# Tripled queries and block-diagonal keys placed by DMA instead of by select matmuls, copies and masks

## What was changed

The rows of `w_qkv` for queries and keys are permuted when their transposes are copied out of PSUM, so that channel c of group g is partition 4c + g of the split tiles. DMAs then copy the split tiles straight into place: per batch 12 for the keys (three parts, four heads of a group; each 32 partitions x 1 KB, written in pieces of 64 keys, 256 B, to eight partitions) and 3 for the queries (each 128 partitions x 2 KB to 32 partitions). For batch 0 SyncE issues eight of the key DMAs and ScalarE the other four and the queries'; for batches 1 to 3 SyncE issues all 15. `Kb`'s zeros are set once by VectorE and GpSimd. The tiles `sel` and `Ks`, the select matmuls, their copies (`q_rows`, `k_rows`), the masks (`k_blocks`) and 0.5 MB of constants are gone. The key projection goes ahead of the query projection, and `values(0)` and `x_T(1)` ahead of all scores of batch 0. The loads of `w2` and `down` are issued behind the transfers of batch 1.

```diff
...
@@ -228,6 +224,29 @@
         def wait_weighted(engine, m):
             name, value = weighted(m)
             engine.wait_ge(S[name], value)
+
+        def place_keys(queue, b, parts):
+
+            if b == 0:
+                queue.wait_ge(S["kz_d"], 1)
+                queue.wait_ge(S["kz_p"], 1)
+            if b == 1:
+                queue.wait_ge(S["kz_p"], 2)
+            for j in parts:
+                queue.wait_ge(S["kl" if j == 1 else "kh"], b + 1)
+                part = kcl if j == 1 else kch
+                for i in range(HG):
+                    to = 32 * j + HD * i
+                    queue.dma_start(Kb[to:to + HD, b % 2, :, :, i].bitcast(F32),
+                                    part[32 * i:32 * i + 32].bitcast(F32)).then_inc(S["kmv"], 16)
+
+        def place_queries(queue, b):
+
+            for j in range(3):
+                queue.wait_ge(S["ql" if j == 2 else "qh"], b + 1)
+                part = qcl if j == 2 else qch
+                queue.dma_start(Qs[32 * j:32 * j + 32, b % 2].bitcast(F32),
+                                part[:].bitcast(F32)).then_inc(S["qmv"], 16)
         block = ctx.enter_context(nc.Block())
@@ -243,13 +262,20 @@
             sp.dma_start(rwn[:, 0:E], router_w).then_inc(S["ld_rw"], 16)
             sp.dma_start(rwn[:, E:E + 1], gate_w).then_inc(S["ld_rw"], 16)
             sp.dma_start(gun[:], gate_up.rearrange("d (c f) -> d c f", c=2)).then_inc(S["ld_gu"], 16)
+            place_keys(sp, 0, (0, 2))
             sp.dma_start(w1n[:], w1.rearrange("e d f -> d e f")).then_inc(S["ld_w1"], 16)
-            sp.dma_start(w2n[:], w2.rearrange("e f d -> f e d")).then_inc(S["ld_w2"], 16)
-            sp.dma_start(dwn[:], down).then_inc(S["ld_dwn"], 16)
             sp.wait_ge(S["kones"], 1)
             for u in range(2):
                 for s in range(NT):
                     sp.dma_start(Kb[MROW:P, u, :, s].bitcast(F32), kone[MROW:P].bitcast(F32)).then_inc(kdma, 16)
+            for b in range(1, B):
+                if b >= 2:
+                    sp.wait_ge(S["s2"], 8 * (b - 1))
+                place_keys(sp, b, (0, 2, 1))
+                place_queries(sp, b)
+                if b == 1:
+                    sp.dma_start(w2n[:], w2.rearrange("e f d -> f e d")).then_inc(S["ld_w2"], 16)
+                    sp.dma_start(dwn[:], down).then_inc(S["ld_dwn"], 16)
             for b in range(B - 1):
                 sp.wait_ge(S["f2"], NT * (b + 1))
                 sp.dma_start(out_v[b], FO[:, b % 2]).then_inc(stored[b], 16)
@@ -267,25 +293,11 @@
             nc.gpsimd.memset(base[:, :, 0:E], math.e).then_inc(S["base_set"], 1)
             nc.gpsimd.memset(base[:, :, E:E + 1], 1 / math.e).then_inc(S["base_set"], 1)
             nc.gpsimd.memset(rwn[:, E + 1:RC], 0.0).then_inc(S["rwz"], 1)
-            nc.gpsimd.memset(Mq[:].bitcast(F32), 0.0).then_inc(S["mzero"], 1)
+            nc.gpsimd.memset(Kb[0:MROW, 0, G - 1].bitcast(F32), 0.0).then_inc(S["kz_p"], 1)
             def w_low(lo, full, hi, hs_, n, signal):
                 pool.wait_ge(hs_, n)
                 nc.gpsimd.tensor_tensor(lo, full, hi.bitcast(F32), ALU.subtract).then_inc(signal, 1)
-
-            def k_blocks(b):
-
-                pool.wait_ge(S["ld_cst"], 16)
-                pool.wait_ge(S["ks"], 2 * b + 2)
-                if b >= 2:
-                    pool.wait_ge(S["s2"], 8 * (b - 1))
-                shape = [MROW, NT, HG, KEYS]
-                for g in (2, 3):
-                    rows_ = Ks[0:MROW, g].bitcast(F32).rearrange("p (s k) -> p s k", s=NT)
-                    nc.gpsimd.tensor_tensor(
-                        Kb[0:MROW, b % 2, g], rows_.unsqueeze(2).to_broadcast(shape),
-                        cst[0:MROW, C_HM:C_HM + HG].unsqueeze(1).unsqueeze(3).to_broadcast(shape),
-                        ALU.mult).then_inc(S["kb_p"], 1)
             def key_columns(b):
@@ -314,10 +326,10 @@
             powers(0, 0)
             powers(0, 1)
             key_columns(0)
-            k_blocks(0)
+            nc.gpsimd.memset(Kb[0:MROW, 1].bitcast(F32), 0.0).then_inc(S["kz_p"], 1)
             powers(0, 2)
+            nc.gpsimd.memset(Mq[:].bitcast(F32), 0.0).then_inc(S["mzero"], 1)
             key_columns(1)
-            k_blocks(1)
             powers(0, 3)
             w_low(rwl[:], rwn[:], rwh[:], S["rwhs"], 1, S["rwls"])
             w_low(gul[:], gun[:], guh[:], S["guhs"], 1, S["guls"])
...
@@ -394,42 +404,16 @@
                 pe.wait_ge(S["xh"], 3 * (b + 1))
                 pe.wait_ge(S["xl"], 3 * (b + 1))
                 if b == 0:
-                    pe.wait_ge(S["wTh"], 1)
-                    pe.wait_ge(S["wTl"], 1)
+                    pe.wait_ge(S["wTh"], 2)
+                    pe.wait_ge(S["wTl"], 2)
                 else:
                     pe.wait_ge(S["vb"], 2 * b)
+                split3(PA[:, 0:KB], wqkvh[:, 1], wqkvl[:, 1], xTh[:, 0:T:2], xTl[:, 0:T:2]).then_inc(S["kc"], 1)
                 split3(PBk[:], wqkvh[:, 0], wqkvl[:, 0], xTh[:], xTl[:]).then_inc(S["qc"], 1)
-                split3(PA[:, 0:KB], wqkvh[:, 1], wqkvl[:, 1], xTh[:, 0:T:2], xTl[:, 0:T:2]).then_inc(S["kc"], 1)
-
-            def select_k(b):
-
-                if b == 0:
-                    pe.wait_ge(S["selr"], 1)
-                pe.wait_ge(S["kh"], b + 1)
-                pe.wait_ge(S["kl"], b + 1)
-                for half in range(2):
-                    if half == 1:
-                        pe.wait_ge(S["qh"], b + 1)
-                        pe.wait_ge(S["ql"], b + 1)
-                    for g in (0, 1):
-                        o = (PA, PBk)[half][0:MROW, g * KB:(g + 1) * KB]
-                        mm(o, sel[:, 2 * half + g, 4:7], kch[:], start=True, stop=False)
-                        i = mm(o, sel[:, 2 * half + g, 5:8], kcl[:], start=False, stop=True)
-                    i.then_inc(S["ks_ps"], 1)
-
-            def select_q(b, g):
-
-                if g < 2:
-                    pe.wait_ge(S["ks"], 2 * b + g + 1)
-                else:
-                    pe.wait_ge(S["qs_a"], 3 * b + g - 1)
-                o = (PA, PBk)[g % 2][0:MROW, :]
-                mm(o, sel[:, g, 0:3], qch[:], start=True, stop=False)
-                mm(o, sel[:, g, 2:5], qcl[:], start=False, stop=True).then_inc(S["qs_ps"], 1)
             def values(b):
-                pe.wait_ge(S["qs_d"], b + 1)
+                pe.wait_ge(S["ql"], b + 1)
                 pe.wait_ge(S["xk"], 2 * b + 2)
                 for s in range(NT):
                     o = PBk[:, s * P:(s + 1) * P]
@@ -442,13 +426,9 @@
                 for half in halves:
                     n = (b * NT + s) * 2 + half
-                    if half == 0:
-                        pe.wait_ge(S["qs_a"], 3 * b + 2)
-                        pe.wait_ge(S["kb_d"], HG * (b + 1))
-                    else:
-                        pe.wait_ge(S["qs_a"], 3 * b + 3)
-                        pe.wait_ge(S["qs_d"], b + 1)
-                        pe.wait_ge(S["kb_p"], 2 * (b + 1))
+                    if s == 0 and half == halves[0]:
+                        pe.wait_ge(S["kmv"], 16 * 3 * HG * (b + 1))
+                        pe.wait_ge(S["qmv"], 16 * 3 * (b + 1))
                     if n >= 2:
                         pe.wait_ge(S["mx"], n - 1)
                     for j in range(2):
...
@@ -561,27 +541,18 @@
             x_T(0)
             warm_up(1)
             qkv(0)
-            select_k(0)
-            for g in range(G):
-                select_q(0, g)
-            scores_q(0, 0, (0,))
+            x_T(1)
             values(0)
-            scores_q(0, 0, (1,))
-            x_T(1)
+            scores_q(0, 0)
             scores_q(0, 1)
             qkv(1)
             scores_q(0, 2)
-            select_k(1)
             scores_q(0, 3)
             for i in range(B - 1):
                 p1 = i + 2 < B
-                select_q(i + 1, 0)
                 max_T(i)
-                select_q(i + 1, 1)
                 if i >= 1:
                     output_T(i - 1)
-                select_q(i + 1, 2)
-                select_q(i + 1, 3)
                 scores_k(i, 0)
                 scores_q(i + 1, 0)
                 if i >= 1:
...
@@ -783,14 +752,14 @@
                     A(Qs[MROW:P, b % 2, g], PC[MROW:P, 0:T], ACT.Copy).then_inc(S["mev_a"], 1)
             def qk_high(b):
+                act.wait_ge(S["kc"], b + 1)
+                if b >= 1:
+                    act.wait_ge(S["kmv"], 16 * 3 * HG * b)
+                A(kch[:], PA[:, 0:KB], ACT.Copy).then_inc(S["kh"], 1)
                 act.wait_ge(S["qc"], b + 1)
                 if b >= 1:
-                    act.wait_ge(S["qs_ps"], G * b)
+                    act.wait_ge(S["qmv"], 16 * 3 * b)
                 A(qch[:], PBk[:], ACT.Copy, scale=QSCALE).then_inc(S["qh"], 1)
-                act.wait_ge(S["kc"], b + 1)
-                if b >= 1:
-                    act.wait_ge(S["ks_ps"], 2 * b)
-                A(kch[:], PA[:, 0:KB], ACT.Copy).then_inc(S["kh"], 1)
             def o_copy(b):
```

(93 more changed lines are left out.)

## What the kernel has to compute

```python
x = x + layernorm(attn(layernorm(x)))
x = x + layernorm(ffn(layernorm(x)))

# attn: qkv = x @ w_qkv.T, split into q, k, v of 16 heads of 8
qh, kh, vh = q[:, :, perm], k[:, :, perm], v[:, :, perm]     # perm: rows of 23 tokens, every other one reversed
kd, vd = kh[..., ::2, :], vh[..., ::2, :]                     # within segments of 128
attn = softmax(einsum('bhsqd,bhskd->bhsqk', qh * scale, kd))
o = einsum('bhsqk,bhskd->bhsqd', attn, vd) -> (B, M, D) @ w_out.T

# ffn: softmax router, top 2 of 8 experts; h = silu(x @ w1[e]); y = h @ w2[e]
routed + sigmoid(x @ gate_w) * (silu(gate) * up) @ down
```

## The kernel as it stood

| | |
|---|---|
| time, median of 3 | 203.04 us (202.86 to 205.32) |
| the profiled execution | 203.04 us, its span 201.3 us |
| busy: PE, DVE, ACT, POOL | 164.5, 143.2, 114.3, 63.6 us |
| granted clock of TensorE, mean | 0.872 |
| chain that ended last | PE 60%, DVE 24%, issue 6%, ACT 4%, DMA 3% |
| DMA | 5.51 MB in 8898 packets |
| masks on DVE (L1090) | 16, 914 ns each, 13.7 us; 6% of the chain |
| masks on POOL (L285) | 8, 1934 ns each, 15.3 us |
| windows 20 to 50 us | granted clock 0.50 |
| windows 100 to 180 us | granted clock 1.00 |

### Its profile

How to read it: one execution, slowest core, us unless ns; L and a number is a source line. 1 busy time by engine, 2 the same in 40 slices (tenths; PEclk the granted TensorE clock), 3 DMA queues, 4 the chain that set the end, 5 groups by cost and what they waited for, 6 DMA issues and landing times.

```text
span 201.3 us, 3645 instructions
## 1 busy us (share of the span) xinstructions
PE 164.5 (82%) x1180; PEld 136.9 (68%) x1180; DVE 143.2 (71%) x506; ACT 114.3 (57%) x273; POOL 63.6 (32%) x54
## 2 busy tenths in 40 slices
PE   7564789499995279973999699999999999999940
PEld 2341677378883169851898488877999789979940
DVE  1579559943129945899468778778599994596793
ACT  2558045556634335666465686699167837667812
POOL 2438221900204700435001202202893408722211
PEclk9999555555579759999799999999999999999996
DMA  6995000000000000000000000000000010010011
GB/s 173 310 233 125 0 2 5 0 0 0 0 3 0 0 0 3 0 0 0 3 0 5 2 0 0 3 3 0 2 3 0 2 52 3 2 54 0 3 52 52
DMA packets 8898, 5.51 MB, mean 27 GB/s; under 512 B 688, under 2 KB 8752, under 8 KB 8880
## 3 DMA queue, kind: packets, MB, share of 16 engines
q1 hardware_dynamic: 8208, 4.95, 9.4%
q10 hardware_dynamic: 672, 0.33, 0.6%
HBM read 3.18 MB, written 1.05 MB: 21 GB/s over the span
## 4 chain that ended last, share of the span: by engine, by line
PE 60%; DVE 24%; issue 6%; ACT 4%; DMA 3%; SPq 1%; POOLq 0%; POOL 0%; ACTq 0%; DVEq 0%
PE bank L661 14%; PE bank L479 7%; DVE Kb L1090 6%; PE bank L389 5%; PE bank L391 5%; PE bank L390 5%; PE bank L456 4%; DVE negm L1113 4%; PE bank L496 3%; DMA wout_n<-in_L_attn_w_out 3%; PE bank L529 2%; DVE X L1261 2%; PE bank L515 2%; DVE ST L1052 1%; PE bank L385 1%
## 5 line engine op out<-in xcount | busy, mean ns | idle before, releaser
L312 POOL TENSOR_TENSOR RS<-VE,nhalf 128x4 f32<-128x4 f32 x15 | 15.1, 1010 | 68.2 <-DVE VE L1057 68.2
L1113 DVE TENSOR_REDUCE negm<-bank 128x8 f32<-128x512 f32 x32 | 20.7, 685 | 14.7 <-PE bank L456 14.6
L1261 DVE SCALAR_TENSOR_TENSOR X<-bank,CW,X 128x128 f32<-128x128 f32 x80 | 22.5, 343 | 7.8 <-PE bank L661 7.7
L661 PEld LDWEIGHTS bank<-w2n,Pr 128*128 128x128 f32 x192 | 25.0, 191 | 2.0
L846 ACT ACTIVATE Pr<-bank 128x512 f32<-128x512 f32 x32 | 18.2, 599 | 14.0 <-PE bank L479 13.8
L661 PE MATMUL bank<-w2n,Pr 128*128 128x128 f32 x192 | 25.2, 275 | 0.0
L955 ACT ACTIVATE Pr<-bank 128x512 f32<-128x512 f32 x27 | 16.3, 604 | 11.9 <-PE bank L391 11.8
L285 POOL TENSOR_TENSOR Kb<-Ks,cst 96x1024 fp32r<-96x1024 f32 x8 | 15.3, 1934 | 20.1 <-ACT Ks L817 18.2
L479 PE MATMUL bank<-Qs,Kb 128*128 128x128 f32 x128 | 20.6, 306 | 0.1
L479 PEld LDWEIGHTS bank<-Qs,Kb 128*128 128x128 f32 x128 | 19.6, 225 | 1.5 <-issue 0.7
L456 PE MATMUL bank<-Kb,Qs 96*128 96x256 f32 x64 | 15.0, 365 | 2.5 <-DVE Kb L1090 2.5
(11 more groups left out here) (145 smaller groups left out, 392.0 us busy)
## 6 DMA issues: line engine op xcount, KB each, us to landing
Kb<-kone SPq DMA_DIRECT2D x8, 128.0 KB, 2.5
X<-in_L_attn_x SPq DMA_DIRECT2D x3, 256.0 KB, 6.3
out<-XN SPq DMA_DIRECT2D x3, 256.0 KB, 2.3
cst<-in_consts SPq DMA_DIRECT2D x1, 543.0 KB, 6.1
w1n<-in_L_ffn_w SPq DMA_DIRECT2D x1, 512.0 KB, 6.4
w2n<-in_L_ffn_w SPq DMA_DIRECT2D x1, 512.0 KB, 7.4
X<-in_L_attn_x ACTq DMA_DIRECT2D x1, 256.0 KB, 4.1
out<-XN SPq DMA_DIRECT2D x2, 128.0 KB, 1.8
```

Of the source, the lines that this page charges most:

```text
L661: i = mm(ps[output_bank(n, s)][:, s * P:(s + 1) * P], lhs[:, s * P:(s + 1) * P], w, start=True, stop=True)
L1113: V.tensor_reduce(negm[:, b % 2, s, 8 * half:8 * half + 8], bank(S1[n % 2], 8, KEYS), AX.X, ALU.max, negate=True).then_inc(S["mx"], 1)
L1261: V.scalar_tensor_tensor(out=acc[:, b, t], in0=ps[output_bank(n)][:, t * P:(t + 1) * P], scalar=CW[:, b, t, k:k + 1], in1=acc[:, b, t], op ...
```

## Expected

The handover from projection to first scores was taken to bound the attention stage, at 15 x 0.6 + 2 = about 11 us. Gains of 13 us less 2 us for TensorE's clock gave 203 - 11 = 192 us, range 186 to 200.

## Measured

The kernel now needs 9.2% more time.

The changed kernel takes 225.62 us in the median of 12 runs (220.62 to 233.68), the kernel before 205.07 us beside it (201.59 to 211.51). The ratio is 1.092, 95% interval 1.078 to 1.105: slower by 9%, where 192 us had been forecast. The ratio compares, for each kernel, only the runs within 1.5% of its fastest; the medians of all runs lie 20.5 us apart. The profiled execution took 223.0 us with a span of 220.9 us. The changed kernel's runs spread over 13 us. TensorE's mean granted clock spreads with them, from 0.749 in the slowest to 0.804 in the fastest, though not in order throughout (227.5 us at 0.802).

The account below looks back on a forecast made before the run.

Parts of the forecast that it names:

- Where the pace is set: In the attention stage, handing a batch from projection to its first score matmul sets the pace; 15.3 us for batch 2.
- The issue: SyncE issues a handover's 15 transfers one after another, at 0.55 to 0.66 us each, summed as 15 x 0.6.
- The landing: At the end of each handover, 2 us were added for transfers to land, with 2.5 us read from earlier transfers.
- Batch 0: Batch 0's handover gains about 2 us, as ScalarE's seven issues and SyncE's eight run side by side.
- The gains summed: Handover gains of about 2 us in batch 0, 4 in batch 1, 4.5 in batch 2, 2.5 in batch 3; sum 13.
- The work taken off the engines: Select matmuls, copies, a 3.72 us VectorE subtraction beside GpSimd masks and four VectorE masks all leave the handover.
- The clock: TensorE idles in longer stretches while transfers land, which counts against the change through its clock; 2 us taken off the gain.
- The case against itself: Each transfer's issue costs 1.1 us or more; three handovers last over 18 us each, end at 212 us; slower: 0.06.

## Looking back

### Why the prediction was wrong

The forecast was 192 us, 11 us faster; the kernel became 20.5 us slower (225.6 against 205.1 us).

The main cause is the length of the placement of keys and queries by DMA, which ends the wait for the first scores of every batch. The way from the high key copy of a batch to its first scores was taken as 11 us and is 17.5 us in each of batches 1 to 3, longer than the 13.3, 15.3 and 12.9 us of selects, copies and masks that it replaced. With most of the placement left out (only a third of the key transfers kept in batches 1 to 3, and query transfers of 16 KB in place of 256 KB in batches 2 and 3) and everything else as changed, the kernel took 197.8 us, 5 us less than the 203.1 us of the kernel before and 28 us less than the change.

- **Where the pace is set.** Right. The forecast said that the handover from the projected keys to the first scores sets the pace of the attention stage. In the profile after, TensorE stands still before the first scores of each batch, 9.24 us in batch 2, and the wait ends with the transfers.
- **The issue.** Right in kind, small in size: 15 x 0.6 = 9 us were taken. Measured are 0.74 us for each of 12 key transfers and 0.63 us for each of three query transfers, 10.7 us in all.
- **The landing.** This is the step that failed most. 2 us were taken for the last landing, from transfers of 128 KB that landed in 2.5 us. Measured are 6.2 us from the end of the last issue, which is 4.2 of the 6.4 us that batch 2's way is longer than forecast (the issue is 1.7, and 0.5 pass from the start of the key copy to the first issue, which the sum did not have). The reading was of another kind of transfer: the queries are 768 KB sent within 1.9 us, each transfer from 128 partitions into 32. They keep all DMA engines busy at about 125 GB/s. With 16 KB in each query transfer in place of 256 KB the way fell from 17.5 to 12.5 us; with the same bytes written to 128 partitions they moved at 367 GB/s and it fell to 13.1 and 13.6 us. The sum counted issues and never set the bytes against a rate.
- **Batch 0.** It was to gain 2 us because two queues issue side by side. Its first scores came 9.3 us later, at 29.7 us; the next batch's keys were only 2.9 us later, as other work had been moved ahead. Holding back the other loads changed nothing (first scores at 30.0 us). Putting batches 1 to 3 on two queues as well gave ways of 18.9, 19.6 and 15.9 us in place of 17.5, not the 12.5 to 13.5 of a shorter issue, with the DMA engines full at 52 to 57 GB/s for part of the time: keys in 256 B pieces and query rows in flight together move slower than the queries alone. The forecast treated issue as the only limit, and two queues shorten only that.
- **The gains summed.** The 4 us for batch 1 were more than its own numbers give: 14.1 us, counted from the query copy, less 11 is 3.1, and from the high key copy the way was 13.3. The other gains were rounded up too, but with the measured ways before all of this is 2.5 us of a miss of over 30.
- **The work taken off the engines.** Right. VectorE's subtraction of 3.7 us beside GpSimd's masks became 0.23 us, and the masks are gone. With most of the placement left out the ways were 6.9 and 8.5 us in batches 2 and 3. None of it shows in the change's time, as those engines no longer end the wait.
- **The clock.** Right in direction, small in size: 2 us were taken off for it. Its mean fell from 0.872 to 0.791. With useless matmuls in the waits it was 0.843 to 0.858, and the kernel took 220.8 us, 4.8 us less in the median, though the fastest runs differ by 0.9 us only. In that run the work between first scores and the next high keys, 110 matmuls or so, took 9.6 us behind batch 1 at the upper level (2.4 GHz), where the change took 15.3, and 17.0 us behind batch 2 with the clock mostly at the lower one (granted clock 0.56), where the change took 12.5. So each wait puts several microseconds at stake, in either direction. Behind the first scores of batch 3 the granted clock is 0.78 over 18 us, where it was 1.00 before, and 5.2 us are lost from there to the end.
- **The case against itself.** The forecast's strongest counter-case named a handover of over 18 us and an end at 212 us, with an issue of 1.1 us or more for each transfer as the reason. The length was nearly right, the reason was not (0.63 to 0.74 us), and the start and the clock carried the time past it.

The account of the 19.6 us between the two profiled spans is then: three ways 11.0 us, the start 2.9 us, the stretch from the first scores of batch 3 to the end 5.2 us, and the two stretches between a batch's first scores and the next one's high keys 0.5 us. That the 5.2 us are the clock's is supported and not isolated: the same stretch took 107.3 us in the change at 0.78, 103.8 us with useless matmuls in the waits at 0.91, 112.1 us with short query transfers at 0.50 and 102.1 us in the kernel before at 1.00, each over its first 18 us and in one profiled run.

What makes the 128 to 32 partition write slow is narrowed to the target: the Trainium skill, page "SBUF — State Buffer", section "Door 1: The DMA port swizzle (why `[64,N]` ≈ `[32,N]`)", says that a transfer's rate depends on how many of 16 ports its partitions reach. By its formula 32 partitions in a row reach 8 of them; an estimate from that is half the rate. The trace agrees in direction and shows a third, 127 against 367 GB/s, so the ports may be part of it and the rest stays open.

### What to carry to other kernels

Before engine work is handed to DMA, make two sums for each handover and take the longer: the number of transfers times the issue time of one on its queue, and all bytes over the rate that this very pattern of source and target partitions reaches, measured once by itself. A landing time read from another transfer holds only for its bytes, its pieces and its partitions. And work that fills an engine's wait at no cost can be missed when it goes: a stretch without matmuls can be paid again in the clock of the work behind it.

### What the runs showed of the hardware beyond expectation

- The same 768 KB from 128 partitions moved at 367 GB/s into 128 partitions and at 127 GB/s into 32.
- 256 B pieces (keys) and query rows sent at the same time by two queues filled the DMA engines at 52 to 57 GB/s (share 1.16 to 1.28) for 4 us. Keys alone ran at 36 GB/s with a share of 0.16 and the queries alone at about 125, so the mixture costs more of the DMA engines' time than its parts: about 14 us of full engines for batch 2 (share 0.87 over 16 us) against 1.6 us (0.16 over 10 us) and 5.8 us (0.97 over 6 us). A key transfer issued by 76.1 us ended the wait at 89.3 us.
- A transfer of 32 KB in 128 pieces of 256 B costs SyncE 0.74 us to issue, more than one of 256 KB in rows of 2 KB (0.63 us).
- Useless matmuls that filled a wait to its end were followed by a granted clock of 1.00 over the next 10 us, where it had been 0.57, and the time of the same work fell from 15.3 to 9.6 us. A wait of 5.69 us was followed by 0.56 in one run, a wait of 9.24 us by 0.85 in another.
- The stretch from the first scores of batch 3 to the end, with the same work in each, took 103.8 us at 0.91, 107.3 us at 0.78 and 112.1 us at 0.50 (granted clock over its first 18 us).
